# A fused expert, attention, expert block: twelve slots half by half in the first expert layer

**Trace summary.** One profiled execution on the slowest core, in us unless ns is written; L12 is line 12 of the kernel. 1 busy time (PEld: TensorE's weight loads), 2 busy tenths in 40 slices (PEclk: granted clock), 3 DMA queues, 4 the chain that ended last, 5 costly groups with the idle time before them and its releaser, 6 DMA issues.

```text
span 966.3 us, 18280 instructions; the slowest of 8 cores (956.2 to 966.3 us)
## 1 busy us (share of the span) xinstructions
PE 709.7 (73%) x4968; PEld 400.8 (41%) x5048; DVE 527.0 (55%) x1377; ACT 477.0 (49%) x782; POOL 324.0 (34%) x317
## 2 busy tenths in 40 slices
PE   5830057999235787889898888889888788419996
PEld 2110023554022344455555555555566555215553
DVE  0032126777142475667667666665667544357783
ACT  0000035465053255667677756676575656126662
POOL 1043023876400343222323312222122101356874
PEclk9965568999668999999999998999999866659999
DMA  8999993653699722649677692211011493274641
GB/s 268 247 180 170 192 195 114 222 189 128 142 221 208 122 45 44 132 92 139 132 132 110 132 156 52 67 44 45 7 45 46 145 329 137 97 275 139 205 164 61
DMA packets 33677, 134.60 MB, mean 139 GB/s; under 512 B 7216, under 2 KB 8880, under 8 KB 28336
## 3 DMA queue, kind: packets, MB, share of 16 engines
q0 software_dynamic: 22784, 79.62, 41.5%
q1 hardware_dynamic: 10800, 53.82, 16.8%
HBM read 157.95 MB, written 50.33 MB: 216 GB/s over the span
## 4 chain that ended last, share of the span: by engine, by line
PE 52%; DMA 16%; DVE 13%; issue 10%; ACT 4%; POOL 2%; another core or an unknown queue 1%; DVEq 1%; SPq 0%; ACTq 0%; POOLq 0%
PE big L397 13%; PE p_d L558 11%; DMA xs<-x,idx 7%; PE p_d L543 6%; PE p_d L534 4%; DMA xtg<-xt 4%; DVE raw L859 3%; PE p_a L598 3%; DMA lx<-x 3%; PE p_t L500 2%; PE big L461 2%; DMA x<-x 2%; PE p_s L488 2%; ACT pp L972 2%; DVE p_s L809 2%
## 5 line engine op out<-in xcount | busy, mean ns | idle before, releaser
L1158 POOL TENSOR_TENSOR t<-raw,rc 128x512 bf16<-128x512 bf16 (+2 forms) x80 | 81.2, 1017 | 376.9 <-ACT raw L992 361.5
L972 ACT ACTIVATE pp<-p_s,mxn 128x384 bf16<-128x384 f32 x256 | 139.4, 584 | 92.4 <-DVE mxn L809 90.8
L397 PE MATMUL big<-w,xTs 128*128 x745 | 180.3, 393 | 3.6 <-ACT xTs L945 1.1
L809 DVE CUSTOM_DVE_ANT_0 p_s<-p_s,msk 128x384 f32<-128x384 f32 x256 | 137.5, 578 | 39.0 <-PE p_s L488 38.2
L980 ACT COPY pT<-p_t 128x768 bf16<-128x768 bf16 x128 | 102.6, 802 | 54.7 <-PE p_t L500 51.6
L397 PEld LDWEIGHTS big<-w,xTs 128*128 128x128 bf16 x768 | 75.5, 100 | 88.2 <-issue 12.8
L859 DVE TENSOR_TENSOR raw<-p_a,rsn 128x512 bf16<-128x512 f32 (+2 forms) x80 | 48.6, 608 | 81.0 <-PE p_a L569 80.4
L769 DVE SCALAR_TENSOR_TENSOR xs<-big,xs 128x512 f32<-128x512 f32 x96 | 64.8, 689 | 34.3 <-PE big L397 32.8
L920 ACT ACTIVATE lnv<-smv,epsc 128x1 f32<-128x1 f32 x48 | 14.2, 295 | 138.4 <-DVE smv L734 138.3
L413 PE MATMUL ptx<-idb,xn 128*128 128x128 bf16 x384 | 32.1, 232 | 68.2 <-ACT xn L936 68.2
L1078 POOL TENSOR_SCALAR xs<-xs,sat,sbt 128x1024 f32<-128x1024 f32 x48 | 57.4, 1196 | 54.2 <-ACT xn L936 52.3
(11 more groups left out here) (117 smaller groups left out, 1098.8 us busy)
## 6 DMA issues: line engine op xcount, KB each, us to landing
w<-wexp POOLq DMA_DIRECT2D x16, 1024.0 KB, 43.5
wexp_bf<-wexp POOLq DMA_DIRECT2D x16, 1024.0 KB, 12.2
w<-wexp_bf SPq DMA_DIRECT2D x16, 1024.0 KB, 15.4
xtg<-xt SPq DMA_DIRECT2D x5, 2048.0 KB, 18.2
lx<-x SPq DMA_DIRECT2D x18, 512.0 KB, 9.8
x<-x SPq DMA_DIRECT2D x16, 512.0 KB, 5.9
x2d<-x SPq DMA_DIRECT2D x16, 512.0 KB, 3.2
wv<-wqkv POOLq DMA_DIRECT2D x1, 2048.0 KB, 24.9
```

What stands on the lines that cost most here:

```text
L397: mm = t.matmul(dst, lhsT, w_k[p][k][:, bass.ds(v, 512)], start=k == 0, stop=k == KC - 1)
L809: v.tensor_tensor_reduce(sc, sc, edge, 1.0, -NEG, ALU.add, ALU.min, mxn[:, i:i + 1]).then_inc(s_mx, 1)
L972: s.activation(pp[j % 2][:, h * 384:(h + 1) * 384], p_s[:, h * 512: h * 512 + 384], AF.Exp, bias=mxn[:, i:i + 1], scale=-1.0).then_inc(s_e ...
L1158: g.tensor_tensor(t1[i % 3][:, 0:m * 128], raw[i % 4][:, 0:m * 128], rc[c % 2][:, f0:f0 + m * 128], ALU.mult).then_inc(s_t1, 1)
```

**Starting point.**

| | before |
|---|---|
| median of 3 executions | 973.52 us (973.41 to 1003.33) |
| the profiled execution's own time | 967.85 us |
| its span, slowest core (all cores) | 966.3 us (956.2 to 966.3) |
| granted TensorE clock, mean of the cores | 0.868 to 0.874 |
| PE, DVE, ACT, POOL busy | 73%, 55%, 49%, 34% |
| software DMA queue (GpSimd) | 79.62 MB, 41.5% of 16 engines' span |
| hardware DMA queue (SyncE) | 53.82 MB, 16.8% |

**Reference program.**

```python
def _L0_ffn_ref(x, gate_w, expert_w):
    scores = jnp.einsum('bsh,eh->bse', x, gate_w)
    chosen = jnp.argmax(scores, axis=-1)
    onehot = jax.nn.one_hot(chosen, gate_w.shape[0], dtype=x.dtype)
    expert_out = jnp.einsum('bsh,efh->bsef', x, expert_w)
    return x + jnp.einsum('bsef,bse->bsf', expert_out, onehot)

def _L0_attn_ref(x, Wqkv, Wout, bout):
    # 16 heads of 64, rotary q and k, window of 128 keys to each side
    qkv = (x @ Wqkv).reshape(n, t, 3, NHEAD, HEAD_DIM)
    ...
    return out @ Wout + bout

x = x + 0.5 * _L0_ffn_ref(_layernorm(x, axis=-1), L0_ffn_gate_w, L0_ffn_expert_w)
x = x + _L0_attn_ref(_layernorm(x, axis=-1), L0_attn_Wqkv, L0_attn_Wout, L0_attn_bout)
x = x + 0.5 * _L0_ffn_ref(_layernorm(x, axis=-1), L0_ffn_gate_w, L0_ffn_expert_w)
```

**Change tried.**

- `HEAD` goes from 7 to 12: the half p = 0 of twelve slots is computed before the first half p = 1. The last seven slots (18 to 24) also go half by half: seven times p = 0, then seven times p = 1.
- GpSimd issues the gathers of these twelve slots at once when the indices are there, and all eight weight transfers of half p = 1 behind them. Before, two of the eight were issued ahead of the indices, six between the first five gathers, and gathers 5 and on each behind a scaling.
- Afterwards three slots are scattered before slot 12 is gathered, and the scatters stay three slots ahead.
- `wv` is loaded once the last p = 0 half is computed (its memory held p = 0 weights), with seven halves p = 1 to come; its transfer is issued ahead of the scatters of slots 18 to 24. `wk` and `wq` are loaded after the first four tiles of x1 for the attention stage have arrived.
- The normalized rows (`xn`) use the next buffer of the ring of transposed rows, which grows from 9 to 13; the two `xn` buffers go.
- The last group of `xtg` (two tiles) is stored densely, so 1 MB and not 2 MB is loaded for it.
- The program of GpSimd in the second expert layer is as before, written out.

The last hunk, the host's layout of `xt`, is left out.

```diff
--- before.py
+++ after.py
@@ -37,12 +37,30 @@
 C_N = C_P + 1
 
 
-HEAD = 7
-XR, XTR = 12, 9
+HEAD = 12
+XR, XTR = 12, 13
+TAIL = 18
 SEQ = [[(s, 0) for s in range(HEAD)] + [(s, 1) for s in range(HEAD)]
-       + [(s, p) for s in range(HEAD, NSL[0]) for p in range(2)],
+       + [(s, p) for s in range(HEAD, TAIL) for p in range(2)]
+       + [(s, 0) for s in range(TAIL, NSL[0])] + [(s, 1) for s in range(TAIL, NSL[0])],
        [(s, p) for s in range(NSL[1]) for p in range(2)]]
 AT = [{x: i for i, x in enumerate(q)} for q in SEQ]
+BATCHES = [[(0, HEAD), (HEAD, NSL[0])], [(0, NSL[1])]]
+W0_USED = AT[0][(NSL[0] - 1, 0)] + 1
+
+
+TURN = [{s: AT[f][(s - 1, 0)] for s in range(1, NSL[f])} for f in range(2)]
+STAT = [{s: AT[f][(s - 4, 0)] for s in range(4, NSL[f])} for f in range(2)]
+SHIFT = [{s: AT[f][(s - 3, 0)] for s in range(3, NSL[f])} for f in range(2)]
+TURN[0][HEAD] = AT[0][(HEAD - 1, 1)]
+for _s in range(HEAD + 1, TAIL + 1):
+    TURN[0][_s] = AT[0][(_s - 1, 1)]
+for _i, _s in enumerate(range(HEAD, NSL[0])):
+    _n = AT[0][(HEAD - 4, 1)] + 2 * _i
+    if _i >= 3:
+        _n = AT[0][(HEAD + _i - 3, 1)] if HEAD + _i - 3 < TAIL else AT[0][(_s - 3, 0)]
+    STAT[0][_s] = _n
+    SHIFT[0][_s] = _n + 1
 GROUPS = [(0, 4), (4, 4), (8, 4), (12, 4), (16, 2)]
@@ -249,7 +267,10 @@
 
     xs = [at(f"xs{i}", 131072 + i * 4096, [128, D], F32) for i in range(XR)]
     xTs = [at(f"xTs{i}", 180224 + i * 2048, [128, D], BF16) for i in range(XTR)]
-    xn = [at(f"xn{i}", 198656 + i * 2048, [128, D], BF16) for i in range(2)]
+
+    def xn(s):
+
+        return xTs[(s + 1) % XTR]
 
     xtg = [at(f"xtg{i}", 131072 + i * 16384, [128, KC * 512], F32) for i in range(3)]
     scg = [at(f"scg{i}", 192512 + i * 2048, [128, 512], F32) for i in range(2)]
@@ -294,7 +315,7 @@
     bout = at("bout", 192064, [128, D], F32)
     x2 = [at(f"x2_{i}", 196160 + i * 4096, [128, D], F32) for i in range(2)]
 
-    top = [204352]
+    top = [206848]
 
     def keep(name, n, dt, size):
         off = top[0]
@@ -411,14 +432,15 @@
                     t.wait_ge(s_xta, SL[f] + s - 1)
                 for k in range(KC):
                     mm = t.transpose(ptx[s % 2][:, k * 128:(k + 1) * 128],
-                                     xn[s % 2][:, k * 128:(k + 1) * 128], idb[:])
+                                     xn(s)[:, k * 128:(k + 1) * 128], idb[:])
                 mm.then_inc(s_xt, 1)
 
             turn(0)
             first = [True, True]
+            turn_at = {n: s for s, n in TURN[f].items()}
             for n, (s, p) in enumerate(SEQ[f]):
-                if p == 0 and s + 1 < NSL[f]:
-                    turn(s + 1)
+                if n in turn_at:
+                    turn(turn_at[n])
                 if first[p]:
                     first[p] = False
                     if f == 0:
@@ -460,7 +482,7 @@
             for k in range(KC):
                 mm = t.matmul(big[0:NE, (g % 4) * 512:(g % 4) * 512 + m * 128],
                               gwc[:, k * NE:(k + 1) * NE],
-                              xtg[g % 3][:, k * 512:k * 512 + m * 128],
+                              xtg[g % 3][:, k * m * 128:(k + 1) * m * 128],
                               start=k == 0, stop=k == KC - 1)
             mm.then_inc(s_gm, 1)
             if g:
@@ -735,8 +757,6 @@
 
         def slots(f):
             def row_stats(s):
-                if s >= NSL[f]:
-                    return
                 v.wait_ge(s_g[s % XR], rows_moved(f, s))
                 settled()
                 if SL[f] + s:
@@ -759,10 +777,16 @@
                 row_stats(s)
                 if s:
                     row_shifts(s - 1)
+            stat_at = {n: s for s, n in STAT[f].items()}
+            shift_at = {n: s for s, n in SHIFT[f].items()}
             for n, (s, p) in enumerate(SEQ[f]):
+                if n in stat_at and stat_at[n] < HEAD:
+                    row_stats(stat_at[n])
+                if n in shift_at:
+                    row_shifts(shift_at[n])
+                if n in stat_at and stat_at[n] >= HEAD:
+                    row_stats(stat_at[n])
                 if p == 0:
-                    row_stats(s + 4)
-                    row_shifts(s + 3)
                     v.wait_ge(s_t, SL[f] + s + 1)
                 v.wait_ge(s_mm, HS[f] + n + 1)
                 half = xs[s % XR][:, p * 512:(p + 1) * 512]
@@ -924,31 +948,28 @@
 
         def slots(f):
             def row_rstd(i):
-                if i < NSL[f]:
+                if lo <= i < hi:
                     rstd(smv[:, 2 * i + 1:2 * i + 2], srs[:, i:i + 1], s_st, SL[f] + i + 1, s_rs)
 
             def row_norm(i):
-                if i >= NSL[f]:
+                if not lo <= i < hi:
                     return
                 s.wait_ge(s_ab, SL[f] + i + 1)
-                if i >= 2:
-                    s.wait_ge(s_xt, SL[f] + i - 1)
-                s.activation(xn[i % 2][:], xs[i % XR][:], AF.Identity, bias=snb[:, i:i + 1],
+                if i + 1 >= XTR:
+                    s.wait_ge(s_mm, HS[f] + AT[f][(i + 1 - XTR, 1)] + 1)
+                s.activation(xn(i)[:], xs[i % XR][:], AF.Identity, bias=snb[:, i:i + 1],
                              scale=srs[:, i:i + 1]).then_inc(s_xn, 1)
 
             def lift_slot(i):
-                if i >= NSL[f]:
+                if not lo <= i < hi:
                     return
                 s.wait_ge(s_xt, SL[f] + i + 1)
-                if i >= XTR:
-                    s.wait_ge(s_mm, HS[f] + AT[f][(i - XTR, 1)] + 1)
                 s.copy(xTs[i % XTR][:], ptx[i % 2][:]).then_inc(s_xta, 1)
 
-            for i in range(-3, NSL[f]):
-                row_rstd(i + 3)
-                if i >= -2:
+            for lo, hi in BATCHES[f]:
+                for i in range(lo - 3, hi):
+                    row_rstd(i + 3)
                     row_norm(i + 2)
-                if i >= -1:
                     lift_slot(i + 1)
@@ -1061,68 +1082,64 @@
                 g.memset(xs[i][:], 0.0).then_inc(s_mem, 1)
             g.wait_ge(s_mem, (f + 1) * XR)
 
-        def slots(f, late):
-            def gather(s):
-                if s >= NSL[f]:
-                    return
-                if s >= XR:
-                    g.wait_ge(s_sct[s % XR], rows_moved(f, s - XR))
-                g.indirect_dma_start(xs[s % XR][:], None, src_d[f][:, :],
-                                     bass.IndirectOffsetOnAxis(ap=idx[:, s:s + 1], axis=0),
-                                     bounds_check=bound[f], oob_is_err=False
-                                     ).then_inc(s_g[s % XR], 16)
-
-            def scale_rows(s):
-                g.wait_ge(s_ab, SL[f] + s + 1)
-                g.wait_ge(s_xn, SL[f] + s + 1)
-                g.tensor_scalar(xs[s % XR][:], xs[s % XR][:], sat[:, s:s + 1], sbt[:, s:s + 1],
-                                ALU.mult, ALU.add).then_inc(s_t, 1)
-
-            def scatter(s):
-                g.wait_ge(s_ep, HS[f] + AT[f][(s, 1)] + 1)
-                g.indirect_dma_start(dst_d[f][:, :],
-                                     bass.IndirectOffsetOnAxis(ap=idx[:, s:s + 1], axis=0),
-                                     xs[s % XR][:], None,
-                                     bounds_check=bound[f], oob_is_err=False
-                                     ).then_inc(s_sct[s % XR], 16)
-
-            g.wait_ge(s_idx, f + 1)
-            for s in range(5):
-                gather(s)
-                if late:
-                    load_w0(*late.pop(0))
-            done = 0
-            for s in range(NSL[f]):
-
-                want = 0 if f == 0 and s < HEAD else s - 1
-                for _ in range(2):
-                    if done < want:
-                        scatter(done)
-                        done += 1
-                gather(s + 5)
-                if late:
-                    load_w0(*late.pop(0))
-                scale_rows(s)
-            for s in range(done, NSL[f]):
-                scatter(s)
+        def gather(f, s):
+            if s >= XR:
+                g.wait_ge(s_sct[s % XR], rows_moved(f, s - XR))
+            g.indirect_dma_start(xs[s % XR][:], None, src_d[f][:, :],
+                                 bass.IndirectOffsetOnAxis(ap=idx[:, s:s + 1], axis=0),
+                                 bounds_check=bound[f], oob_is_err=False
+                                 ).then_inc(s_g[s % XR], 16)
+
+        def scale_rows(f, s):
+            g.wait_ge(s_ab, SL[f] + s + 1)
+            g.wait_ge(s_xn, SL[f] + s + 1)
+            g.tensor_scalar(xs[s % XR][:], xs[s % XR][:], sat[:, s:s + 1], sbt[:, s:s + 1],
+                            ALU.mult, ALU.add).then_inc(s_t, 1)
+
+        def scatter(f, s):
+            g.wait_ge(s_ep, HS[f] + AT[f][(s, 1)] + 1)
+            g.indirect_dma_start(dst_d[f][:, :],
+                                 bass.IndirectOffsetOnAxis(ap=idx[:, s:s + 1], axis=0),
+                                 xs[s % XR][:], None,
+                                 bounds_check=bound[f], oob_is_err=False
```

(67 more changed lines are left out.)

**Predicted.** It took transfers to bound the first expert layer up to about 150 us and TensorE from there to 246.7 us; 973.5 - 13 (fewer halves) - 7 (early wv) = 953.5, so 954 us, range 938 to 970.

**Effect.** Slower: a run takes 3.6% more time than it did.

The change made the kernel slower: 1007.77 us (1005.47 to 1010.82, four executions) against 974.26 us, a ratio of 1.0356 with a 95% interval of 1.032 to 1.0393. Some executions, of whatever kernel, take some per cent longer with one die at a lower granted clock (one of the four behind the 974.26 us took 1003.33): the ratios and intervals leave them out, and the first experiment gives the two of its five executions that had none of it.

A forecast was written before the change was run, and what follows sets the result against it.

The forecast's parts named there:

- the gather issued at 116.83 us: First expert layer before the change: taken as slot 5's, landing behind the weights 32.88 us later, its half starting at 154.70 us.
- 45 halves and 19 transposes of slots in 92 us, 1.75 us a half: First expert layer, up to 246.7 us: TensorE is the bound, at 1.75 us a half and some 0.7 a transpose.
- the 38 halves and 13 transposes left: Work behind the second weights' arrival after the change: 7 x 1.75 + 6 x 0.7 = 16.5 us off that path.
- Seven more gathers ahead of them: Ahead of the second weights: 0.5 MB each, up to 2.4 us, taken as 2, so 14 us later; weights near 158 us.
- 5 us for the smaller `xtg`: Ahead of the second weights: 5 us saved for the 1 MB that xtg no longer loads, set against the gathers' 14 us.
- 13 us from fewer halves behind the weights: First expert layer: weights 3 us behind today's 154.70, TensorE ending near 234 us, so 13 us gained.
- 7 us from wv loaded early: Start of the attention stage: wv's transfer, now about 12 us before its wait for wq ends, moves earlier; 7 us net gain.
- The forecast named both: Start of the attention stage: scatters behind wv, and wk and wq waiting for four tiles, give back some of wv's gain.
- The other side that it named, 976 us: Strongest opposing case: queue dry, gathers at full latency, scatters behind wv, each costing some 10 us or more; no separate chance.

The follow-up runs named there:

- the first experiment: The changed kernel with only VectorE's statistics and shifts put back, four slots ahead from slot 16, half a slot less for slots 12 to 15: 960.46 and 962.67 us.

**Why the prediction was wrong.**

The forecast was 954 us, 20 us less (range 938 to 970); the kernel takes 1007.77 us, 33.5 more than before.

**The main cause, which the forecast did not have.** The change moves the row statistics on VectorE from four slots ahead of the matmuls to two and a half (slot s in front of the addition for (s-3, p = 1), where it was (s-4, p = 0)), and the shifts, which are computed from them, from three to two. ScalarE works in a fixed order: square root for slot i+3, normalization of i+2, copy of the transposes of i+1. With the statistics this late, the copy that lets slot y's matmuls start waits for the statistics of slot y+2, and those for the matmuls of slot y-1. TensorE then works one slot per turn of that loop: 8.55 us a slot and not 3.90 for slots 12 to 17, and the layer's last matmul ends at 277.8 us and not at 245.5 (medians of the cores). With the statistics put back four slots ahead and all else of the change kept, the kernel took 964.21 us, 0.9943 of the kernel before (0.9921 to 0.9965); with only the late statistics put into the kernel before, it took 1020.66 us, 1.0529 of it; with the statistics late but ScalarE's copy taken first, which cuts the loop, it took 979.39 us, 1.0102 of it. The Trainium skill says in "TensorE: Matmul & The Clock Gate", section "Architectural detail: the array is 16× 32×32, not 1× 128×128", that ScalarE's and VectorE's queues are strictly first in, first out. The trace agrees: a copy whose transposes had ended at 198.40 us began at 202.60, behind a square root that had to wait.

The forecast had the link before its eyes and misread it: in the kernel before it took the gather issued at 116.83 us and the half that starts at 154.70 us both for slot 5's. The gather is the seventh, slot 6's, and the half is slot 4's, so already in the kernel before a slot's matmuls waited for rows two slots further on. With 46 halves in the 92 us and not 45 the rate hardly moves (1.75 us a half, 0.6 a transpose).

**The step that failed: "45 halves and 19 transposes of slots in 92 us, 1.75 us a half", carried over to the 38 halves and 13 transposes left, with no wait between them.** The rate is one of TensorE's work, and it holds only as long as nobody else's order sets the pace. The number of halves was right, the rate was taken over without following the new positions of the statistics, the shifts and the transposes, which were in the diff. TensorE was busy for 68.76 of the 99 us from 184 to 283 us. Its granted clock was 0.84 of full speed in that stretch, between its two levels (1.2 and 2.4 GHz); from 200 to 240 us in the kernel before, where it had hardly a gap, it was 1.00. Single halves took 3.3 to 3.6 us at several turns where they take 1.9 at full clock, which lengthened those turns by some 1.5 us.

**The weights: the arrival forecast late.** Seven more gathers ahead of them, less 5 us for the smaller `xtg`, were to bring the second weights to 158 us (by the program it is six more ahead of the last transfer). TensorE went on with them at 152.96 us on the slowest core, at 154.6 in the median. All indices were there 8 us earlier than before (first gather issued at 74.05 us, not at 82.02). Of these, 2.8 us are the last transfer of `xtg` (landed at 50.95 us, not at 53.72), 2.5 the 16 matmuls on it (3.61 us, not 6.09), and 2.7 a single VectorE instruction (1.18 us, not 3.92; on the other cores 0.3 to 3.1, where it was 3.9 to 4.0 on all). No run took the last two apart.

**13 us from fewer halves behind the weights.** With the statistics ahead again, the last expert matmul ended at 238.5 us in the median of the cores, 7 us before the kernel before. From the second weights to that end the forecast counted 75.5 us; it took 86 in the median and 90.6 on the slowest core. The forecast counted no wait for slot 12. All twelve buffers are taken, so its gather stands behind the scatters of slots 0 to 3, and those behind the first matmuls with the second weights; on the slowest core it was issued at 164.66 us and landed at 171.32. TensorE, started at 152.07 us, had done 11 halves by 173.93 and stood still until 183.12. These 9.2 us are most of the 15 missing there (5.0 of them are the stand-still of VectorE told at the end); in the median of the cores the wait was 4.6 us of 11. The 11 halves took 1.99 us each and not 1.75, 2.6 us more, at a granted clock of 0.87, and the two behind the wait 5.78 us and not 3.5, at 0.64: TensorE had stood still before both (23.5 and 9.2 us), and from 190 to 243 us, with hardly a gap, its clock was 1.00. The forecast's rate was that of a TensorE that does not stop.

**7 us from wv loaded early.** It did not come. The gap from the last expert matmul to the first with `wq` was 67.2 us in the median before and 65.5 after. With the statistics ahead, the kernel took 0.9943 of the kernel before with the loads at their new places and 0.9952 with them back at their old ones, the same within some 4 us. The transfer of `wv` stands in front of the last seven scatters in GpSimd's queue: the last scatter, issued at 284.16 us, took 10.81 us to land where it was 2.07, and all engines wait for it (with the statistics ahead GpSimd waited 9.61 us for it, and 0.95 us with the loads back at their old places); then `wk` and `wq` were issued only at 307.63 us, 25 us after the last matmul (before, at 252.84 us, 6 us after it). The forecast named both and set them too low.

**The other side that it named, 976 us,** was built of a dry queue, gathers at full latency and scatters behind `wv`. The scatters were seen, and the gather of slot 12 was late, but neither is what cost the 33.5 us.

**What to carry to other kernels.**

When a diff moves one engine's instruction in a pipeline over several engines, write down for each engine what it does for which slot, and follow one slot's start back: if it arrives at the matmuls of the slot before, the loop's length is the new rate, whatever the engines' busy times say. An engine that runs in fixed order turns a late input for slot y+2 into a late output for slot y, so an input that comes two slots ahead can still be too late. In a trace it shows as all engines and the DMA engines well under full, and a chain of waits that repeats the same five or six links at each slot.

**What the runs showed that was not expected.**

- Between 172 and 180 us VectorE stood still on all four cores of one die ahead of an addition, although TensorE was by its timeline already past the matmuls for it: 6.65 us on the slowest core, put down to "another core or an unknown queue", 6.61, 3.21 and 2.49 us on the three others, and no such wait on the four cores of the other die. The kernel with the statistics ahead has it on the same four cores too (1.5 to 5.9 us); the kernel before has none of over 1.5 us from 165 to 185 us on any core. Its cause stays open; no run took it apart. It is part of the stand-still ahead of slot 12.
- The early part of the layer got faster without gaining much: the twelve halves p = 0 ran from 97 us on at about 3 us a slot, where the first four slots of the kernel before were 7.6 us apart, and TensorE then had no work for 23.10 us until the second weights came.
